# Rebuilding the graph stage of a normalisation and graph-convolution kernel, with all spill stores behind the loads of x

### What is the reference?

```python
# x (64, 128, 1024) as (b, t, n); adj (128, 128) is the weight; bias (128,); gumbel (1024*1024, 2)
h = relu(layernorm(x, axis=-1))                # per (b, t), over n
a = mean(transpose(h, (2, 0, 1)), axis=1)      # (1024, 128): the mean over b
a = a / max(norm(a), 1e-12)
sim = (a @ a.T + 1) / 2
E = (sim + gumbel0 > 1 - sim + gumbel1)        # (1024, 1024), 0 or 1
S = clip(E + E.T, 0, 1)
M = clip(S + eye, 0, 1)
common = M @ M.T
struct = where(S * (common > 1) > 0, common / common.max() * common, 0)
W = E * struct
deg = W.sum(axis=0); dinv = where(deg > 0, deg ** -0.5, 0)
Wn = dinv[:, None] * W * dinv[None, :]
hw = einsum('nbt,to->nbo', transpose(h, (2, 0, 1)), weight)
out = x + transpose(einsum('sd,sbt->dbt', Wn, hw) + bias, (1, 2, 0))
```

### What was edited?

Five things change together.

- All eight stores to the spill are issued behind the last load of x and the first four loads of gumbel; before, five of them stood between loads of x.
- In the first stage the first six samples are loaded one by one, and for the second group of the first round and the last group of the last round the whole chain of small steps to rstd and shift runs at once. The kept products of the weight move by a few pairs.
- In the graph stage the squares of the counts stay in PSUM, where ScalarE squares them in place and VectorE reads them; the pair sum of the last two rows is gone. GpSimd's gumbel differences wait for the normalised mean, its maximum over partitions comes before its column sums.
- VectorE's block sums for quad 0 are spread over the comparisons and the edge rows.
- Quad 1 is no longer made by `ahead`; it is weighed in eight chunks, four around the replication of the column factors and four in quad 0.

```diff
-    SPILLED = list(range(0, PAIRS, GROUP))
+    SPILLED = list(range(0, PAIRS - GROUP, GROUP)) + [PAIRS - GROUP - 2]
-    WEIGHED = range(2 + len(SPILLED) // 2, QUADS)
+    WEIGHED = [1, *range(2 + len(SPILLED) // 2, QUADS)]
+    FIRST_CHUNKS = (BEFORE, AFTER, AFTER, AFTER, (0, 1), (0, 3), (1, 1), (1, 3))
-        squares = view(main, 22 * N, 2 * N).rearrange("p (s n) -> p s n", s=2)
+        def squares(i, c0, c1):
+            return bank((0, 2, 6, 4, 2, 6, 4, 2)[i], 2)[:, c0:c1]
 ...
@@ sync
-                if p >= 14 and (p - 14) % GROUP == 0:
-                    spill_group((p - 14) // GROUP)
             for i in range(GSLOTS):
                 load_gumbel(i)
-            for g in range(5, KEPT // 2):
+            for g in range(KEPT // 2):
                 spill_group(g)
@@ gpsimd
             pool.wait_ge(s_spill[0], 64)
+            pool.wait_ge(s_unit, 2)
             for i in range(GSLOTS, C):
 ...
+            pool.wait_ge(s_pmax, 1)
+            pool.partition_all_reduce(dmax[:, 1:2], dmax[:, 0:1], 128, RMAX).then_inc(s_gmax, 1)
-            for i in range(1, C - 3):
+            for i in range(1, C - 2):
                 pool.wait_ge(s_edge, i + 1)
 ...
-            pool.wait_ge(s_pmax, 1)
-            pool.partition_all_reduce(dmax[:, 1:2], dmax[:, 0:1], 128, RMAX).then_inc(s_gmax, 1)
@@ scalar
             for i in range(C):
                 act.wait_ge(s_com, i + 1)
                 if i < C - 1:
-                    act.activation(right[:, RIGHT[i]:RIGHT[i + 1]], counts(i, 128 * (i + 1), N), ACT.Copy
+                    act.activation(right[:, RIGHT[i]:RIGHT[i + 1]], squares(i, 128 * (i + 1), N), ACT.Copy
                                    ).then_inc(s_right, 1)
 ...
-                act.activation(squares[:, i % 2, 128 * i:N], counts(i, 128 * i, N), ACT.Square).then_inc(s_csq, 1)
+                act.activation(squares(i, 128 * i, N), squares(i, 128 * i, N), ACT.Square).then_inc(s_csq, 1)
 ...
-            relu_of(2)
-            take_ahead(0)
-            relu_of(3)
-            take_ahead(1)
 ...
+            weigh(0, BEFORE)
+            for f in range(2):
+                act.wait_ge(s_rep, 3 + f)
+                act.activation(columns[:, half(f)], ps[:, 1 + f, :], ACT.Copy).then_inc(s_repc, 1)
+            weigh(0, AFTER)
@@ vector
+                    at_once = start and g == 1 or end and g == FOURS - 1
 ...
+                    if at_once:
+                        dve.wait_ge(s_bn, four)
+                        aggregate(g - 1)
+                        long_step(0)
+                        whole_chain(g - 1, four - 1)
+                        for c in range(1, 7):
+                            long_step(c)
 ...
                 dve.tensor_tensor(adj[:, i, :], bank(PSUM3[i % 3], 2), above[:, i, :], ALU.is_gt).then_inc(s_adj, 1)
+                inner_sum(0, i // 4, i % 4)
 ...
+            outer_sums(0)
+            dve.wait_ge(s_cnt, C)
+            dve.reduce_max(dmax[:, 0:1], node[:, 6, :], AX_X).then_inc(s_pmax, 1)
 ...
-                    dve.tensor_tensor(graph[:, i, cols], squares[:, i % 2, cols], adj[:, i, cols], ALU.mult
+                    dve.tensor_tensor(graph[:, i, cols], squares(i, cols.start, cols.stop), adj[:, i, cols], ALU.mult
                                       ).then_inc(s_edge, 1)
-            for f in range(2):
-                dve.wait_ge(s_edge, C + f)
-                dve.tensor_tensor(squares[:, 0, half(f)], graph[:, C - 2, half(f)], graph[:, C - 1, half(f)], ALU.add
-                                  ).then_inc(s_two, 1)
-            outer_sums(0)
-            inner_sums(0, 0)
-            inner_sums(0, 1)
-            inner_sums(0, 2)
-            dve.wait_ge(s_cnt, C)
-            dve.reduce_max(dmax[:, 0:1], node[:, 6, :], AX_X).then_inc(s_pmax, 1)
+                if 2 <= i < 6:
+                    inner_sum(0, 2, i - 2)
@@ tensor
-            for part, source in enumerate((graph[:, C - 3, :], wide[:, :], squares[:, 0, :])):
+            for part, source in enumerate((graph[:, C - 2, :], wide[:, :], graph[:, C - 1, :])):
 ...
-                    ahead(1)
 ...
-            ahead(2)
-            ahead(3)
-            pe.wait_ge(s_lsq, C)
-            replicate(2, C)
+            weigh(0, BEFORE)
+            replicate(1, C)
+            weigh(0, AFTER)
```

More of the change, by code:

```diff
@@ L39, in gnn_kernel @@
     LOADED = range(2, 2 + len(SPILLED) // 2)
-    WEIGHED = range(2 + len(SPILLED) // 2, QUADS)
-    STREAM = [2 * p + b for p in AHEAD + ORDER[2 * WEIGHED[0]:] for b in range(2)]
+    WEIGHED = [1, *range(2 + len(SPILLED) // 2, QUADS)]
+    TURN = {quad: turn for turn, quad in enumerate(WEIGHED)}
+    STREAM = [2 * p + b for quad in WEIGHED for p in ORDER[2 * quad:2 * quad + 2] for b in range(2)]
+    BEFORE, AFTER = (-1, 0), (-1, 1)
+    FIRST_CHUNKS = (BEFORE, AFTER, AFTER, AFTER, (0, 1), (0, 3), (1, 1), (1, 3))
     CHUNKS = ((0, 1), (1, 1), (2, 1), (3, 1), (3, 3), (4, 1), (5, 1), (6, 1))
@@ L174, in gnn_kernel @@
         s_x = [sem(f"s_x{k}") for k in range(XPAIRS)]
-        s_x_first = sem("s_x_first")
+        SINGLE = 3
+        s_x_first = [sem(f"s_x_first{k}") for k in range(SINGLE)]
         s_bn = sem("s_bn")
@@ L277, in half, with chunks @@
             return slice(HALF * j, HALF * j + HALF)
[L279 to L291, removed]
+        def squares(i, c0, c1):
+            return bank((0, 2, 6, 4, 2, 6, 4, 2)[i], 2)[:, c0:c1]
+        PSUM3 = (6, 2, 4)
+        def chunks(quad):
+            if quad + 1 not in WEIGHED:
+                return ()
+            return CHUNKS if quad else FIRST_CHUNKS
         @block.sync
@@ L355, in _ @@
             load_res(1)
-            load_h(3)
-            sp.wait_ge(s_left, C)
+            sp.wait_ge(s_left, C - 1)
             load_res(2)
-            for j in (4, 5, 6):
-                load_h(j)
             for quad in range(QUADS):
@@ L371, in _ @@
                     store(2 * quad - 2)
-                if quad in WEIGHED and quad > WEIGHED[0] - 1 and 4 * (quad - WEIGHED[0]) + 10 < len(STREAM):
-                    load_h(4 * (quad - WEIGHED[0]) + 10)
+                turn = TURN.get(quad + 1, 0)
+                if turn:
+                    load_h(4 * turn + 2)
                 if quad:
@@ L377, in _ @@
                 for m in range(3):
-                    j = 4 * (quad + 1 - WEIGHED[0]) + 7 + m
+                    j = 4 * turn + 3 + m
                     if quad + 1 in WEIGHED and j < len(STREAM):
@@ L470, in first @@
             def first(r):
+                start = isinstance(r, int) and r == 0
+                end = isinstance(r, int) and r > 0
                 for g in range(FOURS):
@@ L473, in first @@
                     std(g, four)
-                    if g or not isinstance(r, int):
+                    if g or not start:
                         for k in (2 * g - 2, 2 * g - 1):
                             relu(k % XPAIRS, r * XPAIRS + k, four - 1)
-                    if g % 2 == 1 and (g > 1 or not isinstance(r, int)):
+                    if g % 2 == 0 and (g or not start) or g == 3 and end:
                         for b in range(2):
-                            keep(r * 2 + (g - 3) // 2, b)
+                            keep(r * 2 + (g + 1) // 2 - 1, b)
             def keep(g, b):
@@ L486, in keep @@
                                ACT.Copy).then_inc(s_kept, 1)
-            rounds(act, PAIRS // XPAIRS, first)
+            rounds_to_last(act, PAIRS // XPAIRS, first)
             relu(XPAIRS - 2, PAIRS - 2, PAIRS // 2 - 1)
             relu(XPAIRS - 1, PAIRS - 1, PAIRS // 2 - 1)
-            keep(ROUNDS - 1, 0)
-            keep(ROUNDS - 1, 1)
             act.wait_ge(s_sum, 1)
@@ L526, in count, with square_right, square_left @@
                                ).then_inc(s_cnt, 1)
-            for i in range(C - 1):
+            for i in range(C):
                 count(i)
+            def square_right(i):
+                if i < C - 1:
+                    act.wait_ge(s_right, i + 1)
+                act.activation(squares(i, 128 * i, N), squares(i, 128 * i, N), ACT.Square).then_inc(s_csq, 1)
+            def square_left(i, j0, j1):
+                act.wait_ge(s_left, i)
+                act.activation(squares(i, 128 * j0, 128 * j1),
+                               ps[:, i % 2, :].bitcast(FP16)[:, 128 * j0:128 * j1], ACT.Square).then_inc(s_lsq, 1)
             for i in range(C):
@@ L534, in _ @@
                 if i < C - 1:
-                    act.activation(right[:, RIGHT[i]:RIGHT[i + 1]], counts(i, 128 * (i + 1), N), ACT.Copy
+                    act.activation(right[:, RIGHT[i]:RIGHT[i + 1]], squares(i, 128 * (i + 1), N), ACT.Copy
                                    ).then_inc(s_right, 1)
-                if i >= 2:
-                    act.wait_ge(s_edge, i - 1)
-                act.activation(squares[:, i % 2, 128 * i:N], counts(i, 128 * i, N), ACT.Square).then_inc(s_csq, 1)
[L540 to L544, removed]
-            relu_of(2)
-            take_ahead(0)
-            relu_of(3)
```

(165 more changed lines are left out.)

151 lines of the change are left out of this document (55 added, 96 removed).

### Where does the old version spend its time?

The page is one execution under the profiler, slowest core; times in us unless marked ns, Lnnn a source line. Parts: engine busy times, 40 slices in busy tenths (PEclk is TensorE's granted clock), DMA queues, the critical chain, the costliest instruction groups (busy, mean ns, idle before and its releaser), DMA issues.

```text
span 990.2 us, 12614 instructions
## 1 busy us (share of the span) xinstructions
PE 915.1 (92%) x4604; PEld 781.3 (79%) x4608; DVE 740.0 (75%) x1489; ACT 351.2 (35%) x561; POOL 215.6 (22%) x179
## 2 busy tenths in 40 slices
PE   1898889766899999999999999999999999999996
PEld 1555565655788888888888888888888888888885
DVE  6988565997997887978585858585857575757586
ACT  2988716421121212223332424242424242424130
POOL 2877730301021111211111111111111111111111
PEclk9999989777999999999999999999999999999999
DMA  8999870210071633614252525252525252524022
GB/s 347 360 421 401 341 316 1 86 43 1 0 255 33 223 128 128 222 47 179 71 185 72 184 73 182 74 182 74 182 75 181 75 181 76 180 77 179 39 90 85
DMA packets 36264, 149.72 MB, mean 151 GB/s; under 512 B 2800, under 2 KB 2928, under 8 KB 33136
## 3 DMA queue, kind: packets, MB, share of 16 engines
q1 hardware_dynamic: 36208, 148.97, 40.7%
HBM read 107.02 MB, written 41.94 MB: 150 GB/s over the span
## 4 chain that ended last, share of the span: by engine, by line
PE 82%; DVE 9%; ACT 3%; issue 2%; DMA 2%; ACTq 0%; SPq 0%; DVEq 0%
PE ps L1253 66%; PE ps L1198 7%; PE ps L1021 4%; DVE bmem L877 2%; ACT main L467 2%; DVE stats L679 2%; PE ps L1036 2%; DMA main<-in_x 2%; PE ps L1077 1%; DVE bmem L870 1%; PE ps L1096 1%; PE ps L1165 1%; ACT bmem L485 0%; DVE bmem L840 0%; DVE main L741 0%
## 5 line engine op out<-in xcount | busy, mean ns | idle before, releaser
L1253 PE MATMUL ps<-bmem,main 128*128 128x256 f32 x3136 | 697.1, 382 | 18.7 <-DVE ps L928 12.2
L1253 PEld LDWEIGHTS ps<-bmem,main 128*128 128x128 f32 x3136 | 593.8, 192 | 98.6 <-DVE ps L928 12.6
L956 DVE TENSOR_TENSOR main<-ps,main 128x512 f32<-128x512 f32 (+1 forms) x128 | 79.3, 623 | 87.9 <-PE ps L1253 87.9
L439 POOL TENSOR_TENSOR main<-main 128x256 f32<-128x256 f32 x32 | 25.2, 787 | 533.4 <-ACT main L596 533.4
L429 POOL TENSOR_TENSOR main<-main 128x256 f32<-128x256 f32 (+1 forms) x96 | 92.8, 992 | 128.9 <-DVE main L949 128.9
L966 DVE TENSOR_TENSOR main<-main 128x256 f32<-128x256 f32 (+1 forms) x256 | 119.4, 538 | 0.0
L573 ACT ACTIVATE main<-ps 128x512 f32<-128x512 f32 x80 | 47.8, 597 | 201.6 <-PE ps L1198 201.6
L679 DVE BATCH_NORM_STATS2 stats<-main 128x6 f32<-128x512 f32 x128 | 82.3, 673 | 11.2 <-DMA main<-in_x 11.2
L822 DVE TENSOR_TENSOR main<-main 128x256 f32<-128x256 f32 x112 | 47.1, 420 | 54.8 <-PE ps L1253 51.5
L1198 PEld LDWEIGHTS ps<-w_sb,main 128*128 128x128 f32 x640 | 84.0, 192 | 4.1
L564 ACT ACTIVATE ps<-ps 128x512 f32<-128x512 f32 x64 | 33.8, 528 | 149.5 <-PE ps L1253 149.5
(11 more groups left out here) (95 smaller groups left out, 535.8 us busy)
## 6 DMA issues: line engine op xcount, KB each, us to landing
main<-in_x SPq DMA_DIRECT2D x63, 1024.0 KB, 7.1
out<-main SPq DMA_DIRECT2D x32, 1024.0 KB, 4.9
main<-in_x SPq DMA_DIRECT2D x46, 512.0 KB, 4.6
spill<-bmem SPq DMA_DIRECT2D x8, 1024.0 KB, 8.8
bmem<-in_L_gnn_gumbel SPq DMA_DIRECT2D x8, 1024.0 KB, 12.3
main<-spill SPq DMA_DIRECT2D x8, 1024.0 KB, 6.8
w_sb<-in_adj SPq DMA_DIRECT2D x1, 64.0 KB, 1.8
bias_sb<-in_L_gnn_bias SPq DMA_DIRECT2D x1, 0.5 KB, 2.1
```

What stands on the lines that cost most here:

```text
L956: dve.tensor_tensor(at, piece(slot, b), at, ALU.add).then_inc(s, 1)
L1253: last = pe.matmul(piece(slot, b)[:, QUARTER * e:QUARTER * (e + 1)], left_[:, blk(c)], right_[:, c, :], start=slot in FRESH and b < 3 and ...
```

### How long did it take before?

| what | value |
|---|---|
| median of 3 runs | 1001.64 us (999.19 to 1002.74) |
| profiled execution, its own time | 991.92 us |
| its span in the profile | 990.2 us |
| TensorE matmul busy | 915.1 us, 92% |
| VectorE busy | 740.0 us, 75% |
| ScalarE busy | 351.2 us, 35% |
| GpSimd busy | 215.6 us, 22% |
| share of line 1253 (the fast product) in the chain that ended last | 66% |
| relu into h1, line 467 | 64 of 128x1024, mean 1231 ns, 74.1 us |
| matmul with the weight, line 1198 | 640 of 128x128, mean 275 ns |
| reading and writing of HBM | 107.02 MB and 41.94 MB |

### What happened to the run time?

Change in run time: -2.3%.

| | kernel before | kernel after |
|---|---|---|
| median | 1000.41 us (994.55 to 1002.74, 4 runs) | 977.15 us (976.04 to 977.9, 4 runs) |
| ratio of after to before | | 0.9768, 95% interval 0.9737 to 0.9799 |
| profiled execution, its span | 991.92, 990.2 us | 977.9, 976.1 us |

The medians differ by 23.3 us, the two spans by only 14.1 us. The profiled execution of the kernel before was one of its quickest: 19 more executions of it had a median of 999.69 us (990.02 to 1004.1). A second trace of it, of 998.85 us and a span of 997.1 us, is therefore set beside the first in all that follows; it differs from the trace of after by 21.0 us.

A forecast was written before the change was run, and what follows sets the result against it. TensorE's products of the sixteen quads set the pace behind the first 267 us, where the change acts. 6 + 2 + 5 + 8.5 - 3 = 18.5 us, less 2 for reappearing waits: 1001.6 - 16.5, about 985 us, range 977 to 993.

The forecast's parts named there:

- the first stage: Start to batch sum: stores no longer between loads of x, ScalarE becomes the limit and starts earlier; 6 us gained.
- quad 0: Eight chunks of weight products before and inside quad 0: 9 us of TensorE, 3 us of it on the path as cost.
- the graph stage: Its first half was to gain about 2 us, its second half 5 us on edges and 8.5 us behind them.
- The stores "should end before the comparisons ask for them": Behind x and four gumbel loads: stores need about 20 us, ending before comparisons at 140; holding back some 10 us was the risk.
- The stretch before the comparisons: Graph stage, first half: seven scalings of 4.82 us freed from GpSimd's subtractions, about 2 us gained, the rest given back.
- Edge matrix and column sums: Graph stage, second half: PSUM squares end edges 5 us sooner; 8.5 us off the following gap, 1 to 2 us of matmuls staying.

### Why the time fell by more than forecast

The prediction was 985 us between 977 and 993; measured were 977.15 us against 1000.41. The time lies 0.15 us within the range, and that it does is in part luck, as terms of the sum were off in both directions: the first stage and quad 0 gave more than forecast, the graph stage much less. The main cause of the outcome is the first stage: with only the spill stores moved behind the last load of x, the kernel before went from 998.68 to 985.95 us, 12.7 of the 23.3 us. The next is one small instruction: with only the zeroing of a piece of PSUM moved ahead of the scaling, it went from 999.69 to 995.07 us, and with that zeroing put back the changed kernel went from 977.15 to 984.76 us.

- First stage, forecast at 6 us because the loads of x would no longer share the transfers with five stores: right in mechanism for the kernel before, too small in size. The batch sum started at 119.52 us against 123.11 in the trace that was read, but against 130.97 in a second trace of the same kernel, 11.4 us. The trace behind the forecast was of an execution of 991.92 us where 19 others had a median of 999.69; VectorE waited 11.2 us for x in it and 21.6 in the second one. The estimate took its 6 us from a quick execution and subtracted them from the median of 1001.64 us; the warning was in the table of the kernel before, where the profiled execution lies 10 us under the median.
- The stores "should end before the comparisons ask for them": they did, but an earlier reader was missed. VectorE's gumbel differences write where the stores read, and they stand ahead of the batch sum in VectorE's order. VectorE idled 13.55 us for the stores, TensorE ran dry behind it, and the granted clock fell to 0.51 at 120 to 130 us. With the stores back between the loads and all else of the change kept, the time was 976.39 us, no different: there the stage ends only 2.0 us later, the clock stays at 1.00 and the first comparison comes 1.8 us earlier. So moving the stores is worth 12.7 us to the kernel before and nothing measurable to the median beside the other edits; the two are ways to the same gain, and the shares can't be added. The first comparison shows it: it starts at 142.06 and 149.12 us in the kernel before, at 133.15 with the stores alone moved, at 133.42 with all but the stores moved, and at 135.18 with both (133.55 and 136.71 in two variants with both). Which of the other edits (single first samples, the chain at once, the kept products moved, GpSimd's differences held back) does it wasn't tried one by one.
- The stretch before the comparisons, forecast at 2 us because GpSimd's subtractions leave the scalings of the diagonal: 2.5 to 3.3 us. The eight scalings took 1.66 us without GpSimd beside them, against 4.82 us for seven beside it. Part was given back as forecast, a block sum of 0.41 us taking 1.96 beside the differences.
- Edge matrix and column sums, forecast at 5 us because squares read from PSUM would let the edge products run beside GpSimd, and at 8.5 us because the work that filled the 9.8 us behind the last edge product would leave: the step that failed. From the last comparison to the first step on the column sums it was 46.6 us before and 44.7 us after, a gain of 1.9 us. The edge products did escape GpSimd, 1.23 us each against 3.26, and the last one ended 33.4 us after the start of the last comparison (147.57 to 180.96) instead of 36.8 (154.05 to 190.85): 3.4 of the forecast 5 us. From the first edge product to the end of the last it took 4.0 us less (16.0 against 20.0), but the first began 0.6 us later behind the last comparison, as three block sums of 3.4 us now stand ahead of it. The gap behind it, from the last edge product to the first step on the column sums, did not shrink by 8.5 us: it grew by 1.5 us, from 9.8 to 11.35 us (180.96 to 192.31). With the filling work gone two other limits stood just below: five sums on GpSimd of 2.36 us until 185.2, and TensorE's 48 column-sum matmuls, 10.7 us at a granted clock of 0.50, where I had counted 1 to 2 us. In the kernel before the same 48 took 7.3 us, because the last 32 ran at 0.94, behind products of the weight. And of the 5.18 us of such products that the forecast put into that gap (198.68 to 203.86), only 2.0 us lay before its end at 200.68. Letting GpSimd start sooner, by putting its maximum behind the sums, left the time at 977.36 us, because TensorE's sums took over as the last wait.
- Quad 0, forecast to cost 3 us for the eight chunks of weight products: a gain. From the first scaling to quad 0's block additions it was 53.7 us against 58.9 and 57.9. The zeroing of quad 0's last piece had stood behind some 25 us of VectorE's preparation, and TensorE waited 12.19 us for it with three of four pieces done. The change also moves it forward, ahead of the first scaling, in two lines that stand neither in the list of changes nor in the cuts of the diff that the prediction was made with. The kernel before with that alone has 53.35 us there, 0.4 us less than the kernel after. With the zeroing late in both it is 60.1 us with the chunks and 58.9 and 57.9 us without. So by these traces the chunks cost 0.4 to 2.2 us and not 3; no run changed them alone.

The Trainium skill, "SBUF — State Buffer", section "SBUF: two separate sides", says that VectorE and GpSimd share a pair of ports as an exclusive lock, which a VectorE instruction with two SBUF inputs takes against a GpSimd instruction that reads SBUF. The traces agree: 3.26 us for two SBUF operands and 1.23 us with one in PSUM, both beside a GpSimd addition of some 2.35 us that reads SBUF.

On the clock, the rows show that TensorE stood idle for 4.55 us until 121.88 us, and that the granted clock, 1.00 at 110 to 120 us, was 0.51 (1.2 GHz) at 120 to 130 us. The Trainium skill, "TensorE: Matmul & The Clock Gate", section "HAM oscillation — how this bites in real kernels", names waits for transfers as what does this to a kernel; here the wait for the stores reached TensorE through VectorE.

### What carries over to other kernels?

When the profiled execution lies clear of the median, some stage of it is not the one that is being timed, here the first: read a second trace, or take the difference as a term of its own. In the whole diff look for any instruction that another engine waits for and that moves within its engine's stream, however short it is; 0.27 us of zeroing was worth 4.6 to 7.6 us. And before pricing the removal of work that fills a wait, list what ends the same wait next, and allow for the lower of TensorE's two clocks there: with the work gone all 48 column-sum matmuls here ran at 0.50, where the last 32 had run at 0.94.

### What did the runs show of the hardware?

- The same sixteen matmuls of 128x1 took 1.95 us at a granted clock of 1.00 and 3.55 to 3.57 us at 0.50 to 0.51. In the kernel before, with 16 products of 128x128 ahead of them, the last 32 took 3.77 us at a granted clock of 0.94.
- GpSimd's maximum over the partitions is shown with 0.38 us, but its first addition behind it started 7.65 us after the end of it (6.76 and 7.36 us in two other traces), with rows to add there by 168.3 us. With the maximum last the additions began on the second row instead, at 169.93 us, and the last ended 2.6 us sooner.
- VectorE's waits for x were 11.2, 18.8 and 21.6 us in three traces of kernels with the same first stage, and the batch sum began at 123.11, 128.30 and 130.97 us; with the stores behind x it began between 118.97 and 120.68 in four traces, and with the stores between the loads but the rest of the change at 121.54.
